# Decoder layer with routed experts: first weights streamed per slot, second weights split once per expert

## The edit

w1 is no longer kept in SBUF. SyncE reads each slot's expert number and loads that expert's w1 (1 MB) from memory into one of four buffers, four slots ahead. w2 is loaded during stage B as before, but rounded (ScalarE) and its rest taken (VectorE 6 experts, GpSimd 2 experts) once per expert, at the end of stage B and around the routing. Both parts of all eight experts stay in SBUF. TensorE reads the slot's expert number itself and addresses both parts of w2 by it.

```diff
+        w1_now = [put(f"w1_{k}", KD * F) for k in range(2)]
...
+        w1_now += [Dm["w1_2"], Dm["w1_3"]]
...
             def expert_weights(e):
-                sp_.dma_start(split(w1_sb[:, bass.ds(e * (KD * F), KD * F)], KD),
-                              w1_t[bass.ds(e, 1)].rearrange("o (k p) f -> p (o k) f", p=P)).then_inc(S["ld_w1"], 16)
-                sp_.dma_start(split(w2_sb[:, bass.ds(e * (KF * D), KF * D)], KF),
+                if not isinstance(e, int) or e > 0:
+                    sp_.wait_ge(S["ld_w2"], 16 * e)
+                sp_.dma_start(split(w2_of(w2_raw, e), KF),
                               w2_t[bass.ds(e, 1)].rearrange("o (k p) d -> p (o k) d", p=P)).then_inc(S["ld_w2"], 16)
+
+            def slot_w1(s, k, e):
+                if not isinstance(s, int) or s >= RING:
+                    sp_.wait_ge(S["d_h_done"], 2 * (s - RING) + 2)
+                sp_.dma_start(split(w1_now[k], KD),
+                              w1_t[bass.ds(e, 1)].rearrange("o (k p) f -> p (o k) f", p=P)).then_inc(w1_in[k], 16)
...
+            sp_.wait_ge(S["b_rows_out"], 16 * G)
+            sp_.wait_ge(S["c_experts"], 1)
+            expert = Experts(sp_, 0)
+            for s in range(2):
+                slot_w1(s, s, expert(s))
+            sp_.wait_ge(S["c_prefix"], 3)
+            for s in range(2, RING):
+                slot_w1(s, s, expert(s))
...
 # GpSimd, after stage B
+            rest_w2(3)
+            rest_w2(4)
...
 # TensorE
-                pe.wait_ge(S["d_w1_copied"], s + 1)
+                pe.wait_ge(w1_in[k], 16 * turn + 16)
...
-                        matmul(bank[6][:, 0:D], hT_hi[par][:, f, :], w2_hi[:, f, :], start=(f == 0), stop=False)
-                        matmul(bank[6][:, 0:D], hT_hi[par][:, f, :], w2_lo[:, f, :], start=False, stop=False)
-                        mm = matmul(bank[6][:, 0:D], hT_lo[par][:, f, :], w2_hi[:, f, :], start=False, stop=(f == KF - 1))
+                        matmul(bank[6][:, 0:D], hT_hi[par][:, f, :], w2_rows(w2_hi, e, f), start=(f == 0), stop=False)
+                        matmul(bank[6][:, 0:D], hT_hi[par][:, f, :], w2_rows(w2_lo, e, f), start=False, stop=False)
+                        mm = matmul(bank[6][:, 0:D], hT_lo[par][:, f, :], w2_rows(w2_hi, e, f), start=False, stop=(f == KF - 1))
...
+            expert = Experts(pe, 0)
             for s in range(PEEL):
-                slot(s, s, (s + 2) // RING)
+                slot(s, s, 0, expert(s))
             with pe.Fori(0, (LOOP - PEEL) // RING) as it:
+                expert = Experts(pe, RING * it + PEEL)
+                for k in range(RING):
+                    expert(k)
                 for k in range(RING):
-                    slot(RING * it + k + PEEL, k, it + 1 + (k + 2) // RING)
+                    slot(RING * it + k + PEEL, k, it + 1, expert(k))
...
 # ScalarE, last group of stage B and after
+            copy_prT(G - 1)
+            round_w2(0)
+            copy_gT(G - 1)
+            for e in (1, 2, 3):
+                round_w2(e)
+            xhat(G - 2)
+            copy_xl_t(G - 2)
+            round_w2(4)
+            round_w2(5)
...
             def prepare(s, par, e):
                 relu_lo(s, par, e)
                 round_hT(s, par, 0)
-                if e_next is not None:
-                    copy_w1(s + 1, 1 - par, e_next)
-                round_w2(s, 0, e)
                 round_hT(s, par, 1)
-                round_w2(s, 1, e)
...
 # VectorE, per slot
                 hT_rest(s, par, 0)
-                w2_rest(s, 0, e)
+                add_b2_last()
                 hT_rest(s, par, 1)
-                add_b2_last()
-                w2_rest(s, 1, e)
```

More of the change, by code:

```diff
@@ L131, in decoder_program, with w2_of @@
         arena = put("arena", ARENA)
-        w1_sb = put("w1_sb", E * KD * F)
-        w2_sb = put("w2_sb", E * KF * D)
+        w2_hi = put("w2_hi", E * KF * D, F32R)
+        w2_at = put.at
+        w2_lo = put("w2_lo", E * KF * D, F32R)
         weights_end = put.at
+        w2_raw = Placed(w2_at)("w2_raw", E * KF * D)
+        def w2_of(part, e):
+            return part[:, bass.ds(e * (KF * D), KF * D)]
         put = Placed(WEIGHTS_AT)
@@ L168, in decoder_program @@
         put = Placed(WEIGHTS_AT - 4 * ARENA)
-        w2_hi, w2_lo = (split(put(name, KF * D, F32R), KF) for name in ("w2_hi", "w2_lo"))
+        w1_now = [put(f"w1_{k}", KD * F) for k in range(2)]
         hT_hi = [split(put(f"hT_hi{k}", F, F32R), KF) for k in range(2)]
@@ L173, in decoder_program @@
         assert put.at <= WEIGHTS_AT
-        Dm = take(x_flat[:, :], [("rows", RING * 2 * D), ("w1_0", KD * F), ("w1_1", KD * F), ("b2", E * D)])
+        Dm = take(x_flat[:, :], [("rows", RING * 2 * D), ("w1_2", KD * F), ("w1_3", KD * F), ("b2", E * D)])
         b2_sb = split(Dm["b2"], E)
         slot_rows = split(Dm["rows"], RING)
-        w1_now = [Dm["w1_0"], Dm["w1_1"]]
+        w1_now += [Dm["w1_2"], Dm["w1_3"]]
         Cm = take(x_flat[:, :], [("lo_hot", TILES * P), ("hi_hot", TILES * SP_), ("hi_val", TILES * 2 * SP_)])
@@ L193, in decoder_program @@
         gather_i, scatter_i, expert_i = (idx[:, 2 * TILES + k * SP_:2 * TILES + (k + 1) * SP_] for k in range(3))
-        names = """ld_x0 ld_x1 ld_x ld_inw ld_lane ld_dt ld_outw ld_wb ld_ct ld_c ld_w1 ld_w2 ld_b2
+        names = """ld_x0 ld_x1 ld_x ld_inw ld_lane ld_dt ld_outw ld_wb ld_ct ld_c ld_w2 w2_hi w2_lo ld_b2
             fills_set dt_zeroed row_signs ident_set consts_set neg_d_set dt_rowsum dt_rounded dt_split inw_hi_set inw_lo_set
@@ L204, in decoder_program @@
             c_step c_ealpha c_prefix c_hi_hot c_hi_alpha c_slots c_experts c_map
-            d_gather_col d_scatter_col d_xT_done d_xT_ready d_w1_copied d_h_done d_hT_act d_hT_dve d_hT_hi d_hT_lo d_w2_hi d_w2_lo d_y_half d_y_done d_yb
+            d_gather_col d_scatter_col d_xT_done d_xT_ready d_h_done d_hT_act d_hT_dve d_hT_hi d_hT_lo d_y_done d_yb
             d_o_ready d_scattered_0 d_scattered_1""".split()
@@ L209, in decoder_program @@
         gath = [sem(f"d_gathered_{i}") for i in range(RING)]
+        w1_in = [sem(f"d_w1_in_{i}") for i in range(RING)]
         scat = [S[f"d_scattered_{i}"] for i in range(2)]
@@ L332, in _ @@
             rows_out(G - 1)
-            sp_.wait_ge(S["c_map"], 1)
-            sp_.dma_start(b2_sb, b2.rearrange("(o e) d -> o e d", o=1).broadcast_to([P, E, D])).then_inc(S["ld_b2"], 16)
+            sp_.wait_ge(S["b_rows_out"], 16 * G)
[6 more added lines that the diff above has]
+                slot_w1(s, s, expert(s))
+            sp_.dma_start(b2_sb, b2.rearrange("(o e) d -> o e d", o=1).broadcast_to([P, E, D])).then_inc(S["ld_b2"], 16)
+            with sp_.Fori(0, (LOOP - PEEL) // RING) as it:
+                expert = Experts(sp_, RING * it + PEEL)
+                for k in range(RING):
+                    slot_w1(RING * it + k + PEEL, k, expert(k))
+            expert = Experts(sp_, LOOP)
+            for s in range(LOOP, SLOTS):
+                slot_w1(s, s % RING, expert(s - LOOP))
         @block.gpsimd
@@ L426, in step_b, with rest_w2 @@
                 base_rows(i)
+            def rest_w2(e):
+                pool.wait_ge(S["w2_hi"], e + 1)
+                nc.gpsimd.tensor_tensor(w2_of(w2_lo, e), w2_of(w2_raw, e), w2_of(w2_hi, e), ALU.subtract) \
+                    .then_inc(S["w2_lo"], 1)
             step_b(0, True, True)
@@ L770, in xT, with hidden @@
                 mm.then_inc(S["d_xT_done"], 1)
-            def hidden(s, par):
-                pe.wait_ge(S["d_w1_copied"], s + 1)
+            def hidden(s, k, turn):
+                par = k % 2
+                pe.wait_ge(w1_in[k], 16 * turn + 16)
                 pe.wait_ge(S["d_xT_ready"], KD * s + KD)
@@ L777, in hidden @@
                         at = (half * KF // 2 + f) * P
-                        for k in range(KD):
+                        for d in range(KD):
                             mm = matmul(bank[2 + 2 * par + half][:, f * P:(f + 1) * P],
-                                        w1_now[par][:, k * F + at:k * F + at + P], xT_d[:, k, :],
-                                        start=(k == 0), stop=(k == KD - 1))
+                                        w1_now[k][:, d * F + at:d * F + at + P], xT_d[:, d, :],
+                                        start=(d == 0), stop=(d == KD - 1))
@@ L782, in hidden, with w2_rows, y_part @@
                     mm.then_inc(S["d_h_done"], 1)
-            def y_part(s, par):
+            def w2_rows(part, e, f):
+                return part[:, bass.ds(e * (KF * D) + f * D, D)]
+            def y_part(s, par, e):
                 if not isinstance(s, int) or s > 0:
                     pe.wait_ge(S["d_yb"], s)
+                else:
+                    pe.wait_ge(S["w2_lo"], E)
                 for half in range(2):
                     pe.wait_ge(S["d_hT_lo"], 2 * s + half + 1)
-                    pe.wait_ge(S["d_w2_lo"], 2 * s + half + 1)
@@ L790, in y_part @@
```

(67 more changed lines are left out.)

## The computation

```python
aff = x @ centroids.T                      # [4096, 8]
assign = argmax(aff, axis=1)               # one expert per token
xhat = (x - mu) * rsqrt(var + eps)
xn = xhat * ln_g[e] + ln_b[e]              # per expert e
h = relu(xn @ w1[e].T + b1[e])             # 256 -> 1024
y = x + h @ w2[e].T + b2[e]                # 1024 -> 256
out = x + a * y + (1 - a) * x,  a = sigmoid(x . centroid[e])
```

## The kernel as it stood

| | |
|---|---|
| time, median of 3 runs | 668.95 us (664.71 to 670.01) |
| profiled execution, its time | 663.88 us |
| its span | 661.8 us |
| TensorE busy | 596.5 us, 90% |
| VectorE busy | 535.3 us, 81% |
| ScalarE busy | 481.9 us, 73% |
| GpSimd busy | 266.4 us, 40% |
| DMA share, 305 to 320 us (stage B) | 1.07, 333 GB/s |
| DMA share, 500 to 550 us (slots) | 0.19, 57 GB/s |
| TensorE busy, 500 to 550 us | 50.00 of 50 us, granted clock 1.00 |
| TensorE busy, 331 to 345 us (end of stage B) | 8.40 of 14 us, granted clock 0.54 |
| DVE `w_lo<-w_sb,w_hi` L1441, x78 | 95.0 us |
| ACT `x_flat<-w_sb` L1025 (w1 copy), x39 | 74.0 us |
| ACT `w_hi<-w_sb` L1044 (w2 rounding), x78 | 81.2 us |

### Profiler output for the unedited kernel

The page is one execution under the profiler, slowest core; times in us unless marked ns, Lnnn a source line. Parts: engine busy times, 40 slices in busy tenths (PEclk is TensorE's granted clock), DMA queues, the critical chain, the costliest instruction groups (busy, mean ns, idle before and its releaser), DMA issues. The chain is left out here.

```text
span 661.8 us, 13603 instructions
## 1 busy us (share of the span) xinstructions
PE 596.5 (90%) x4050; PEld 532.5 (80%) x4050; DVE 535.3 (81%) x1170; ACT 481.9 (73%) x887; POOL 266.4 (40%) x314
## 2 busy tenths in 40 slices
PE   5878899899999779999959889999999999999991
PEld 4656677677777557889849789999999999999991
DVE  3779999999989585887644939999898989998982
ACT  3788788887886535777722059898989898989880
POOL 3004043142232362676641422445455464463631
PEclk8989999999999789989956999999999999999997
DMA  8500000000000004599977031121211111221200
GB/s 293 152 2 1 0 1 1 0 0 0 1 0 1 1 16 150 171 314 322 307 229 238 16 113 42 55 64 55 59 56 54 61 53 56 60 63 44 69 22 0
DMA packets 34452, 52.06 MB, mean 79 GB/s; under 512 B 2383, under 2 KB 24272, under 8 KB 34292
## 3 DMA queue, kind: packets, MB, share of 16 engines
q1 hardware_dynamic: 29156, 36.19, 17.0%
q0 software_dynamic: 4992, 14.43, 7.3%
q10 hardware_dynamic: 272, 1.05, 0.4%
HBM read 39.07 MB, written 13.50 MB: 79 GB/s over the span
## 5 line engine op out<-in xcount | busy, mean ns | idle before, releaser
L779 PE MATMUL bank<-slot_xT,x_flat 128*128 128x128 f32 x1248 | 145.7, 275 | 1.3 <-DVE slot_xT L1421 1.3
L779 PEld LDWEIGHTS bank<-slot_xT,x_flat 128*128 128x128 f32 x1248 | 142.5, 192 | 1.6 <-issue 1.6
L370 POOL TENSOR_TENSOR yv<-yv,gz 128x512 f32<-128x512 f32 x32 | 53.0, 1665 | 141.6 <-DVE yv L1134 141.6
L1441 DVE TENSOR_TENSOR w_lo<-w_sb,w_hi 128x1024 fp32r<-128x1024 f32 x78 | 95.0, 1219 | 7.2 <-ACT w_hi L1044 7.1
L791 PE MATMUL bank<-w_hi,hT_hi 128*128 128x256 f32 x312 | 91.4, 293 | 2.1 <-DVE slot_o L1448 2.1
L1025 ACT ACTIVATE x_flat<-w_sb 128x2048 f32 x39 | 74.0, 1899 | 22.1 <-DVE idx L1403 22.1
L792 PE MATMUL bank<-w_lo,hT_hi 128*128 128x256 f32 x312 | 88.0, 282 | 0.0
L793 PE MATMUL bank<-w_hi,hT_lo 128*128 128x256 f32 x312 | 87.9, 282 | 0.0
L1044 ACT ACTIVATE w_hi<-w_sb 128x1024 fp32r x78 | 81.2, 1042 | 1.4 <-PE bank L793 1.4
L455 POOL DMA_INDIRECT x_flat<-token_rows,gather_cols x39 | 38.8, 996 | 100.3 <-DVE slot_o L1452 97.0
L1109 DVE SCALAR_TENSOR_TENSOR xc<-bank,lane_sb,xc 128x508 f32<-128x508 f32 (+2 forms) x96 | 64.6, 736 | 10.1 <-ACT xc L840 9.9
(11 more groups left out here) (169 smaller groups left out, 1271.6 us busy)
## 6 DMA issues: line engine op xcount, KB each, us to landing
w_sb<-in_w_t SPq DMA_DIRECT2D x16, 1024.0 KB, 8.2
token_rows<-arena SPq DMA_DIRECT2D x8, 1024.0 KB, 5.4
x_flat<-in_x SPq DMA_DIRECT2D x1, 3072.0 KB, 15.9
arena<-in_ctx_t SPq DMA_DIRECT2D x8, 256.0 KB, 6.9
arena<-in_ctx SPq DMA_DIRECT2D x8, 256.0 KB, 6.4
uu<-in_in_w_t ACTq DMA_DIRECT2D x1, 1024.0 KB, 6.3
x_flat<-in_x SPq DMA_DIRECT2D x2, 512.0 KB, 6.5
x_flat<-in_b SPq DMA_DIRECT2D x1, 1024.0 KB, 5.1
```

Of the source, the lines that this page charges most:

```text
L370: nc.gpsimd.tensor_tensor(yv[:, c, :], yv[:, c, :], gz[par][:, c, :], ALU.mult) \
L779: mm = matmul(bank[2 + 2 * par + half][:, f * P:(f + 1) * P], w1_now[par][:, k * F + at:k * F + at + P], xT_d[:, k, :], start=(k == 0), st ...
L1441: v.tensor_tensor(w2_lo[:, fs, :], split(w2_sb[:, bass.ds(e * (KF * D) + half * 4 * D, 4 * D)], 4), w2_hi[:, fs, :], ALU.subtract).then_in ...
```

## A guess before measuring

TensorE was taken to bound the slot stage. Gains of 4 and 2 us against losses of 1 at the first slot and 16 on TensorE's sequencer made 669 + 11, rounded down to 678 us for more hiding, range 660 to 700.

## On the chip

The kernel now needs 4.0% more time.

| kernel | time, median | ratio to the kernel before, 95% interval |
|---|---|---|
| before (beside the change) | 666.83 us | |
| after | 693.26 us (691.58 to 694.52) | 1.0404 (1.0368 to 1.0441) |
| before (beside the experiments) | 665.66 us | |

The change makes the kernel 4.0% slower, 26.4 us by the medians. The prediction was 678 us, with a range from 660 to 700. The profiled execution of after took 693.75 us.

The account below looks back on a forecast made before the run.

Parts of the forecast that it names:

- The steady loop gives nothing: Slot loop: TensorE alone sets the 6.65 us between slots, so work taken off ScalarE and VectorE gains nothing.
- Reads of expert numbers cost 13 us on TensorE: TensorE's sequencer: 39 reads at about 0.5 us are 20 us, a third hidden behind queued matmuls, 13 us lost.
- Run-time addresses cost 3 us: TensorE's slots: 24 matmuls each with 46 ns of register work for an address, mostly hidden, 3 us exposed.
- The roundings fit into idle stretches: Splitting w2 was to fit idle engine time; together with the first w1 transfer, 0 to 2 us lost.
- 4 us won at the end of stage B: End of stage B: with 8 MB less to load, about 4 us back from VectorE's 6.13 us wait for TensorE.
- 2 us won in the last slot: Last slot: the second product no longer waits for the rest of w2, about 2 us gained.
- 1 us lost at the first slot: First slot: the first w1 transfer lands about when the first gather does; with the roundings 0 to 2 us, summed as 1.

## Afterwards

### Why the prediction was wrong

The direction was right. The size, 11 us by its own sum and then rounded down to 9, was less than half of the 26.4 us measured. The differences below are taken from each kernel's ratio to the kernel before at 665.66 us; by it the changed kernel stands at 692.6 us, 26.9 us slower. In the order of the forecast's steps:

**The steady loop gives nothing.** Right. ScalarE and VectorE lost 192 us of busy time, and the distance between two slots stayed at 6.65 us, because TensorE set it before and after.

**Reads of expert numbers cost 13 us on TensorE.** Right in cause, and near in size partly by luck. Added alone to the kernel before, they cost 14.2 us. The forecast took 0.5 us for each of 39 reads and let a third of the sum hide. A read takes 0.73 us, 28.5 us for all, and about half of that shows: the two errors nearly cancel. Nor is a fixed share hidden: the queue covers 2.0 us, and the loss comes from four reads standing in a row at the top of each of the eight loop turns. With the same 39 reads one ahead of each slot, the changed kernel took 677.57 us, 14.4 us less by the ratios, and its 36 hidden parts of the loop took 239.64 us instead of 253.00. Here the Trainium skill, "TensorE: Matmul & The Clock Gate", section "Architectural detail: the array is 16× 32×32, not 1× 128×128", states an engine queue 64 deep for TensorE; the trace agrees that there is a queue that runs on over the reads, and shows 2.0 us of it, about 17 matmuls of 0.12 us with their weight loads; that it is 64 deep no run here shows.

**Run-time addresses cost 3 us.** Wrong, they cost nothing that shows. The forecast gave each of the 24 matmuls of a slot register work of 46 ns. By the rows of the w2 matmuls 16 have it, eight with 46 ns and eight with 32 ns. With the addresses kept and the reads spread, slots start 6.65 to 6.66 us apart, and 36 of them take 0.1 us longer than before.

**"The roundings fit into idle stretches."** This is the step that failed. Splitting w2 once per expert, together with the first w1 transfer, was priced at 0 to 2 us. The splitting cost 8.5 us: with the reads of expert numbers it made the outcome. Of the 16 us between the sum of 11 and the 26.9 measured, these are 8.5. The step looked at whether each engine was free, not at what two engines hold together. Beside GpSimd's two w2 rests, VectorE's two routing steps took 4.23 and 4.60 us instead of 0.43 each; they are on the path. Beside VectorE's rests (the part of w2 that rounding leaves), GpSimd's row sums took 6.30 us instead of 2.77, of which 0.8 us reached the path, and its first gather instruction 3.12 us instead of 1.23. With GpSimd's two rests replaced by plain copies on ScalarE, the routing steps fell back to 0.42 us and the kernel took 4.7 us less. With all rests but the first replaced so, the row sums and the gather instruction fell back too, to 2.78 and 1.23 us, and the kernel took 8.5 us less. The copies have the size of the rests but not their values, so these kernels price the change and don't replace it. The Trainium skill, "SBUF — State Buffer", section "SBUF: two separate sides", says that a VectorE operation with two SBUF inputs and a GpSimd operation that reads SBUF take turns at one pair of ports, each for its whole instruction, and that ScalarE never waits for another engine there. The trace agrees: VectorE's stretched steps of 4.23 and 4.60 us last about as long as one GpSimd rest each, 9.17 us for two, and ScalarE's copies stretched neither engine's rows.

**4 us won at the end of stage B.** Wrong, no gain shows. TensorE's wait of 1.84 us for the ctx transfer is gone, but its matmul starts 1.38 us behind VectorE's reciprocal instead of 1.34, released by a copy of ScalarE, and the stretch from the reciprocal to the add took 6.35 us against 6.28. Counted from the kernel's start, the add came at 338.48 and 341.93 us in two traces with the old loads and at 339.05 to 341.89 us in six with the new. The forecast took an idle time of 6.13 us for the price of a wait that was 1.84 us of it. TensorE ran near half clock in both kernels (granted clock 0.53 from 331 to 360 us before and 0.53 from 334 to 363 us after), and the matmuls and copies behind the transfer still had to be gone through.

**2 us won in the last slot.** Nearly right, 1.3 us. From the last hidden part's start to the end it was 22.9 us before (638.95 to 661.8) and 21.5 us after (670.48 to 692.0).

**1 us lost at the first slot.** Too small. The first gather landed 9.53 us after its issue instead of 5.85, and the first hidden part took 5.24 us instead of 3.81 at a granted clock of 0.71. About 2 us of this is the gather instruction held up by VectorE's rests, counted above. The rest was not settled: with the rests moved the gather took 7.22 us, and 8.85 us in a run that also sent the w1 transfers of slots 2 and 3 and the one of b2 later. In that run the 2 MB of w1 for slots 0 and 1 still moved beside the gather, with the DMA engines busy 0.93 of the time from 383 to 392 us; whether they delay it was not tested.

The main cause of the measured outcome is therefore twofold: 14.4 of the 26.9 us (4.04% of 665.66 us) are TensorE's reads of expert numbers bunched at the top of the loop, and 8.5 us are the w2 rests of VectorE and GpSimd in each other's way around the routing. With the reads spread, the rests replaced by copies on ScalarE, and two w1 transfers later, the kernel took 669.54 us, 3.8 us over the kernel before. These last 3.8 us lie at the first slot, and their cause is open.

### What to carry to other kernels

Where a loop on the engine that sets the time needs values read at run time, place each read ahead of its own use: a single read here vanished behind queued matmuls, four together stopped TensorE for 1.1 to 1.6 us every turn. An idle VectorE beside an idle GpSimd is not two free engines: before moving a long operation with two SBUF inputs into such a stretch, look at which short steps of the other engine are on the path there, since each may last as long as the long one. And an idle time in a trace is not the price of the wait that ends it.

### What the runs showed of the hardware

The stretching works in both directions (VectorE's steps from 0.43 to 4.23 and 4.60 us, GpSimd's row sums from 2.77 to 6.30 us) and reaches the DMA instructions of GpSimd: a gather instruction went from 1.23 to 3.12 us. In the trace it stands as busy time of the held operation, not as a wait. A read on TensorE's sequencer is 305 ns of load, 151 ns and 46 ns of register work and 18 ns of check by the rows' medians, and 0.73 us from one read to the next. TensorE's clock is part of every comparison around the routing: with the same code there but for one read of an expert number, the stretch from the first routing step to the first product by w2 was 39.5 us in the kernel before and 41.7 us in the kernel with only the reads added (360.23 to 401.94), whose granted clock was 0.81 from 360 to 375 us and 0.77 from 375 to 390, against 1.00 in both.
